# The first pair's convolutions and the class token's chain, interleaved with the involution's strips

## What was changed

In the first pair only, TensorE does two convolutions ahead (`FIRST_AHEAD`) and then one more in each of the first six strips, as the looped pairs already do with five; ScalarE takes the relus in the same order. The class token's chain, which stood behind the last strip, is cut in six steps, and TensorE takes step 0 to 5 behind the work of strips 6, 7, 8, 10, 11 and 12. VectorE takes the projection's weights, the bias split and the chain's first norm behind the masks of strips 2, 3 and 4, and the chain's steps each behind the masks of the strip that follows TensorE's. ScalarE's GELU of the class token stands before the copy of the twelfth strip. The instructions of the steps are the same as before.

```diff
+        FIRST_AHEAD = 2
+        CLS_STRIPS = (6, 7, 8, 10, 11, 12)
...
             def involution(j, norm2=True):
-                if norm2:
-                    relus(j, range(CONV_AHEAD))
+                ahead = CONV_AHEAD if norm2 else FIRST_AHEAD
+                relus(j, range(ahead))
...
-                        if norm2 and CONV_AHEAD + g < NCONV:
-                            relus(j, (CONV_AHEAD + g,))
+                        if ahead + g < NCONV:
+                            relus(j, (ahead + g,))
...
                         act.wait_ge(s_app, at(j, NG, q + 1))
 
+                        if not norm2 and g == CLS_STRIPS[5]:
+                            act.wait_ge(s_setup, 35)
+                            for h in range(NH):
+                                last = nc.scalar.activation(ccol[:, 2 + h:3 + h], pa[:, 0, 4 + h:5 + h],
+                                                            ACT.Gelu_apprx_tanh, bias=b1t[:, h:h + 1])
+                            last.then_inc(s_setup, 1)
...
-            def involution(j):
+            def first_involution(j):
+
                 for g in range(NG):
                     for u in range(2):
                         mask_taps(j, g, u)
-
+                    if g == 2:
+                        dve.wait_ge(s_load, N_SETUP_LOADS)
+                        projection_weights()
+                    if g == 3:
+                        split_bias()
+                    if g == 4:
+                        cls_norm(11, crow, cxn)
+                    if g - 1 in CLS_STRIPS:
+                        class_token(CLS_STRIPS.index(g - 1))
+                class_token(5)
...
+            def class_token(step):
+                if step == 0:
+                    pe.wait_ge(s_y3, at((0, 0), NCONV, NCONV))
+                    pe.wait_ge(s_load, N_SETUP_LOADS)
+                    pe.wait_ge(s_setup, 18)
+                    nc.tensor.transpose(pa[0:64, 0, 0:1], cxn, const("ident", 1)[:, 0:1]).then_inc(s_setup, 1)
+                if step == 1:
+                    pe.wait_ge(s_setup, 20)
+                    mm(pa[0:1, 0, 0:192], ccol[0:64, 0:1], wqkv[0:64, :, :].rearrange("p a d -> p (a d)"),
+                       start=True, stop=True).then_inc(s_setup, 1)
+                if step == 2:
+                    pe.wait_ge(s_setup, 23)
...
+                if step == 3:
+                    pe.wait_ge(s_setup, 32)
...
+                if step == 4:
+                    pe.wait_ge(s_setup, 34)
...
+                if step == 5:
+                    pe.wait_ge(s_setup, 36)
...
             def involution(j):
...
+                ahead = CONV_AHEAD if looped else FIRST_AHEAD
                 if not looped:
-                    for n in range(NCONV):
+                    for n in range(ahead):
                         conv(j, n)
-                    pe.wait_ge(s_y3, at(j, NCONV, NCONV))
...
-                        if looped and CONV_AHEAD + k < NCONV:
-                            conv(j, CONV_AHEAD + k)
+                        if ahead + k < NCONV:
+                            conv(j, ahead + k)
...
+                    if not looped and k in CLS_STRIPS:
+                        class_token(CLS_STRIPS.index(k))
```

More of the change, by code:

```diff
@@ L740, in first @@
                 act.wait_ge(s_bn3, 1)
-                relus((0, 0))
                 involution((0, 0), norm2=False)
[L744 to L748, removed]
                 for q in range(LQ):
@@ L902, in cls_norm @@
                 nc.vector.tensor_scalar(dst, dst, cst1[:, 3:4], None, ALU.mult).then_inc(s_setup, 1)
[L904 to L935, removed]
@@ new lines, in class_token @@
+            def class_token(step):
+                if step == 0:
+                    after(19)
+                    nc.vector.tensor_copy(ccol[0:64, 0:1], pa[0:64, 0, 0:1]).then_inc(s_setup, 1)
+                if step == 1:
+                    after(21)
+                    nc.vector.tensor_copy(cqkv, pa[0:1, 0, 0:192])
+                    nc.vector.tensor_copy(ck.rearrange("p (e j) -> p e j", e=2),
+                                          pa[0:1, 0, 64:128].rearrange("p (j e) -> p e j", e=2)).then_inc(s_setup, 1)
+                    after(22)
+                    nc.vector.scalar_tensor_tensor(ctmp, cqkv[:, 0:64], 1.0, cqkv[:, 64:128], ALU.mult, ALU.mult,
+                                                   accum_out=cst1[:, 4:5]).then_inc(s_setup, 1)
+                if step == 2:
+                    after(24)
+                    nc.vector.tensor_scalar(P0[:, :], pa[:, 1, 0:64], GAMMA ** -128.0, None, ALU.mult)
+                    nc.vector.scalar_tensor_tensor(ch2, cqkv[:, 128:192], cst1[:, 4:5], crow,
+                                                   ALU.mult, ALU.add).then_inc(s_setup, 1)
+                    cls_norm(25, ch2, cxn2)
+                if step == 3:
+                    after(33)
+                    nc.vector.tensor_copy(ccol[0:64, 1:2], pa[0:64, 0, 0:1])
+                    nc.vector.tensor_tensor(cbase, ch2, cxn2, ALU.add).then_inc(s_setup, 1)
+                if step == 5:
+                    after(37)
+                    nc.vector.tensor_tensor(cy, pa[0:1, 0, 64:128], b2t[0:1, :], ALU.add)
+                    nc.vector.tensor_tensor(w_cls[:, :], pa[0:1, 1, 64:65], brt[0:1, :], ALU.add).then_inc(s_setup, 1)
+                    after(38)
+                    nc.vector.tensor_copy(wt[0:1, :, 0:1].rearrange("p u c -> p (u c)"),
+                                          w_cls[:, :].broadcast_to([1, 2])).then_inc(s_setup, 1)
+                    after(39)
@@ L962, in first @@
             def first():
[L963 to L967, removed]
+                first_involution((0, 0))
                 for q in (0, 1, 2):
@@ L1235, in fill, with class_token @@
                 last.then_inc(s_xt, 1)
+            def class_token(step):
+                if step == 0:
+                    pe.wait_ge(s_y3, at((0, 0), NCONV, NCONV))
+                    pe.wait_ge(s_load, N_SETUP_LOADS)
+                    pe.wait_ge(s_setup, 18)
+                    nc.tensor.transpose(pa[0:64, 0, 0:1], cxn, const("ident", 1)[:, 0:1]).then_inc(s_setup, 1)
+                if step == 1:
+                    pe.wait_ge(s_setup, 20)
+                    mm(pa[0:1, 0, 0:192], ccol[0:64, 0:1], wqkv[0:64, :, :].rearrange("p a d -> p (a d)"),
+                       start=True, stop=True).then_inc(s_setup, 1)
+                if step == 2:
+                    pe.wait_ge(s_setup, 23)
+                    for u in range(2):
+                        last = mm(pa[64 * u:64 * u + 64, 1, 0:64], ck, cqkv[:, 128:192], start=True, stop=True)
+                    last.then_inc(s_setup, 1)
+                if step == 3:
+                    pe.wait_ge(s_setup, 32)
+                    nc.tensor.transpose(pa[0:64, 0, 0:1], cxn2, const("ident", 1)[:, 0:1]).then_inc(s_setup, 1)
+                if step == 4:
+                    pe.wait_ge(s_setup, 34)
+                    for h in range(NH):
+                        mm(pa[:, 0, 4 + h:5 + h], w1t[0:64, 128 * h:128 * h + 128], ccol[0:64, 1:2],
+                           start=True, stop=True)
+                    mm(pa[0:1, 1, 64:65], ccol[0:64, 1:2], wrt[:, :], start=True, stop=True).then_inc(s_setup, 1)
+                if step == 5:
+                    pe.wait_ge(s_setup, 36)
+                    for h in range(NH):
+                        last = mm(pa[0:1, 0, 64:128], ccol[:, 2 + h:3 + h], w2t[:, h, :],
+                                  start=(h == 0), stop=(h == NH - 1))
+                    last.then_inc(s_setup, 1)
             def involution(j):
@@ L1493, in _, with first @@
             pe.wait_ge(s_setup, 5)
[L1495 to L1524, removed]
+            def first():
+                involution((0, 0))
                 pe.wait_ge(s_setup, 39)
@@ L1527, in class_token @@
                 pe.wait_ge(s_tab, 32)
-            def first():
-                involution((0, 0))
-                class_token()
                 pe.wait_ge(s_strd, at((0, 0), NG, NG))
```

## The program it belongs to

```python
def tok(x, ...):                                   # the involution
    y = relu(batch_norm(einsum('oc,bchw->bohw', conv1_w, x) + conv1_b))
    wdyn = einsum('ok,bkhw->bohw', conv2_w, y) + conv2_b          # nine taps per pixel
    out = einsum('bckhw,bkhw->bchw', unfold3x3(x), wdyn)
    return out.reshape(b, h * w, c)

h = tok(x, ...)
h = concatenate([broadcast(cls_tok), h], axis=1)
h = h + retention(layernorm(h), W_Q, W_K, W_V)
h = h + routed_ffn(layernorm(h), wr, br, w1, b1, w2, b2)          # gelu(h @ w1 + b1) @ w2 + b2
```

## Baseline

| what | value |
|---|---|
| time, median of 3 runs | 688.64 us (684.56 to 689.47) |
| profiled execution: its own time, its span | 685.93 us, 684.1 us |
| TensorE busy (matmul) | 565.2 us, 83% of the span |
| VectorE busy | 513.6 us, 75% |
| GpSimd busy | 361.6 us, 53% |
| ScalarE busy | 341.1 us, 50% |
| mean granted TensorE clock | 0.933 of full speed |
| loads of X (256 KB each), issue to landing, median | 4.7 us |

### Its profile

How to read it: one execution, slowest core, us unless ns; L and a number is a source line. 1 busy time by engine, 2 the same in 40 slices (tenths; PEclk the granted TensorE clock), 3 DMA queues, 4 the chain that set the end, 5 groups by cost and what they waited for, 6 DMA issues and landing times. The chain is left out here.

```text
span 684.1 us, 21481 instructions
## 1 busy us (share of the span) xinstructions
PE 565.2 (83%) x8664; PEld 443.5 (65%) x8664; DVE 513.6 (75%) x1179; ACT 341.1 (50%) x652; POOL 361.6 (53%) x255
## 2 busy tenths in 40 slices
PE   3894289999887989999887989899887989874686
PEld 2483168767765768767766768757765777653565
DVE  1145948977788878966888879966898789867666
ACT  3752323447556734457466724466556632342334
POOL 0000834789516735799327545899138346889000
PEclk9997559999999999999999999999999999987779
DMA  6226010101161421001160511001160410000005
GB/s 201 118 80 155 6 61 3 63 4 38 51 139 24 128 60 66 3 2 49 50 151 22 137 33 64 2 3 59 59 132 3 94 33 3 2 2 1 1 2 124
DMA packets 77669, 38.09 MB, mean 56 GB/s; under 512 B 69382, under 2 KB 76166, under 8 KB 76294
## 3 DMA queue, kind: packets, MB, share of 16 engines
q1 hardware_dynamic: 77314, 36.02, 20.0%
q10 hardware_dynamic: 260, 0.72, 0.3%
HBM read 19.95 MB, written 16.78 MB: 54 GB/s over the span
## 5 line engine op out<-in xcount | busy, mean ns | idle before, releaser
L482 POOL TENSOR_TENSOR st<-st,half 128x16 f32<-128x16 f32 x32 | 96.3, 3011 | 17.9 <-DVE st L777 17.5
L509 POOL TENSOR_TENSOR qk<-terms 128x256 f32<-128x256 f32 x64 | 46.8, 732 | 107.9 <-DVE terms L960 107.9
L705 ACT ACTIVATE terms<-ps,b1t 128x512 f32<-128x512 f32 x128 | 80.7, 683 | 36.7 <-PE ps L1437 36.7
L662 ACT ACTIVATE V<-pa 128x256 f32<-128x256 f32 x61 | 23.5, 385 | 131.7 <-DVE terms L960 114.8
L477 POOL TENSOR_TENSOR xn<-X,st 128x1024 f32<-128x1024 f32 x23 | 43.8, 1904 | 80.9 <-DVE st L770 80.8
L805 DVE TENSOR_TENSOR taps<-ps,cst 126x320 f32<-126x320 f32 (+1 forms) x104 | 45.6, 479 | 48.4 <-PE ps L1266 48.2
L1437 PE MATMUL ps<-xT,w1t 64*128 64x256 f32 x512 | 80.1, 436 | 0.0
L1469 PE MATMUL pa<-w2t,terms 128*64 128x64 f32 x2048 | 76.9, 230 | 0.0
L1303 PE MATMUL pa<-wproj,xT 64*128 64x192 f32 x488 | 58.4, 358 | 19.4 <-ACT V L662 17.6
L1469 PEld LDWEIGHTS pa<-w2t,terms 128*64 128x64 f32 x2048 | 74.1, 146 | 0.0
L958 DVE TENSOR_TENSOR terms<-pa,cos_t 128x512 f32<-128x512 f32 x61 | 42.1, 691 | 22.7 <-PE pa L1303 21.1
(11 more groups left out here) (178 smaller groups left out, 1245.8 us busy)
## 6 DMA issues: line engine op xcount, KB each, us to landing
X<-h_scratch SPq DMA_DIRECT2D x32, 256.0 KB, 4.7
out_dram<-yraw SPq DMA_DIRECT2D x32, 256.0 KB
h_scratch<-strip SPq DMA_DIRECT2D x48, 160.0 KB, 1.8
sq<-in_x_dram SPq DMA_DIRECT2D x7, 1024.0 KB, 5.0
yraw<-in_x_dram SPq DMA_DIRECT2D x1, 1024.0 KB, 7.4
cos_t<-in_position_tables_dram SPq DMA_DIRECT2D x1, 1024.0 KB, 4.9
sin_t<-in_position_tables_dram SPq DMA_DIRECT2D x1, 1024.0 KB, 7.1
cst<-in_small_constants_dram ACTq DMA_DIRECT2D x1, 695.5 KB
```

Source lines behind the costliest of these rows:

```text
L482: nc.gpsimd.tensor_tensor(st[:, q, 4, :], st[:, q, 3, :], half[:, 0:2 * CQ], ALU.pow).then_inc(s_rstd, 1)
L509: nc.gpsimd.tensor_tensor(o[:, :, 0, :, :], a[:, :, 0, :, :], b[:, :, 0, :, :], ALU.subtract)
L705: nc.scalar.activation(hid[:, k % 2, h, :, :], ps[:, 2 * (k % 2):2 * (k % 2) + 2, 256 * h:256 * h + 256], ACT.Gelu_apprx_tanh, bias=b1t[:, ...
```

## A guess before measuring

TensorE bounds the strips, GpSimd's roots count: 3.5 us won, 7.8 lost, so loads of X come 4.3 later at 62.2; plus 12.6 gives roots at 74.8 against 74.40, 0.4 us lost. Predicted 688.5 us, range 683 to 692.

## Measured

Run time went down by 0.5%.

| | before | after |
|---|---|---|
| time, median of 20 runs each | 688.59 us | 685.32 us |
| ratio, 95% interval | | 0.995 (0.9926 to 0.9973) |
| profiled execution: its time, its span | 685.93, 684.1 us | 681.22, 679.4 us |

The account below looks back on a forecast made before the run.

Parts of the forecast that it names:

- the sum: Layer norm's roots on GpSimd: 62.2 + 12.6 = 74.8 against 74.40, so 0.4 us lost, later pairs untouched.
- the side case: Among the strips: if the waits hide better than thought, up to 4 us are won, 684.5.
- What gates the end of the first pair's involution: In the layer norm, GpSimd's row of roots at 74.40 counts, 16.45 us behind the first load of X.
- The convolutions fill TensorE's waits for the relus: Before the first strip: six moved convolutions hold 7.0 us of TensorE; taking them in between puts strips about 3.5 us ahead.
- The chain among the strips gives that back: Among the strips, each chain step waits for VectorE to mask a strip first; estimated 7.8 us more for the strips.
- the activation table's load of 1.28 us: In the chain, this load, hidden so far, now stands before the twelfth strip's copy.
- With VectorE free the third quarter's load gates the roots: Layer norm: third quarter there some 10 us behind the first issue, sum and first variance 2.6 more; 12.6 to the roots.
- The strongest way to slower: Waits among the strips make TensorE's clock fall to half, costing about 8 us, ending at 697; slower overall 0.06.

## Afterwards

### Why the prediction was right in its range and half wrong in its sum

The prediction was no change: 688.5 us, within 683 to 692, 0.87 on within 1%. The kernel took 685.32 us, 0.5% under before. The range and the chances held, but the sum, which said that the roots come 0.4 us later, was off by 3.4 us of theirs. The range held in part by its width: single executions of the kernel before ran from 684.17 to 693.25 us. What came is the side case that the prediction named, that the waits hide better than it thought and up to 4 us are won. Point by point:

- **What gates the end of the first pair's involution: right.** The prediction named GpSimd's row of roots in the layer norm, and took an us of theirs for an us of the kernel. In the profiles they came at 74.40 before and 71.44 after, 3.0 us earlier, and the medians differ by 3.3; when the change ran again it was 2.3 and 1.3. With the convolutions alone moved they came 2.8 us earlier and the medians differed by 2.2; with the chain alone moved 1.3 us later, and 1.9.
- **The convolutions fill TensorE's waits for the relus: right.** 3.5 us were forecast; the seventh strip opened at 36.44 instead of 40.26, 3.8 us earlier, and moving the convolutions alone brought the loads of X 3.1 us forward and the time to 0.9968 of before (0.9951 to 0.9986).
- **The chain among the strips gives that back: right in kind, too large in size.** 7.8 us were forecast for the steps, an estimate without a split. From the seventh strip's opening to the last strip's copy it took 15.95 us before (40.26 to 56.21) and 21.25 after (36.44 to 57.69): 5.3 us. This is the term that failed. The six openings behind the seventh strip came 0.1, 0.8, 1.2, 0.0, 0.7 and 1.3 us later than the 2.09 us of before each, and the last part took 1.1 us more. The prediction put the activation table's load of 1.28 us in front of the twelfth strip's copy; but that load ran from 54.50, while TensorE was still applying that strip's taps (from 54.52), so that most of it was hidden: before the change the copy came 0.82 us behind the start of that work, so by this distance 0.8 us of the load passed in a wait that was there anyway. With the six steps behind the strips the same stretch took 15.95 us again, so the 5.3 us are theirs. So the loads of X came 1.5 us later (57.95 to 59.44), not 4.3.
- **With VectorE free the third quarter's load gates the roots: right, a little too long.** 12.6 us from the first load to the roots were forecast; measured were 12.0 after the change, 12.0 with the chain alone moved and 12.1 with the steps behind the strips, against 16.45 before and 16.76 with the convolutions alone, where the chain still stood in front of the first sum.
- **The strongest way to slower did not come.** It was that the waits make TensorE's clock fall to half among the strips, for some 8 us, a price for which the prediction gave no working. The clock did not fall among the strips: it was granted at 1.00 in each stretch of 10 us from 10 to 50 us, and fell in the one after, when the strips had ended.

The main cause of the measured outcome: the convolutions fill TensorE's idle time and put the strips 3.8 us ahead, and the chain's move earns a little less than it costs: it brings the roots 4.45 us nearer to the first load of X (16.45 to 12.0), because VectorE no longer comes out of the chain into the first sum, and it lengthens the strips, behind which that load stands, by 5.3 us. 3.8 + 4.45 - 5.3 is the 3.0 us that the roots gained.

The runs show the same of the two parts alone. With only the convolutions moved the kernel took 0.9968 of the time before (0.9951 to 0.9986). The chain alone among the strips made it slower, just clear of the noise (1.0024, 1.0002 to 1.0045), though it freed VectorE just as much. With the convolutions and the early VectorE work kept in between, and only the steps that go from TensorE to VectorE and back put behind the strips, the kernel took 679.44 us (0.988, 0.9845 to 0.9916; 5.2 us under before when only executions with a mean granted TensorE clock of about 0.931 are compared, two of its four): the steps then ran beside the last store and the loads of X, ended at 60.87, before X was there, and cost the strips nothing. With the weights, the bias split and the first norm behind the strips as well, 4.5 us in the trace of before (54.92 to 59.46), the chain ended only at 64.71, 9.9 us behind the first load, and gated the first sum.

Not settled: the profiled pair of executions differs by 4.7 us in span, 1.7 more than the roots. In the trace of before the clock is at 0.50 until 101 us, in that of after only until 89 (columns as in the windows above; of before):

```profile
98.00:100.00 2.00, 2.00 (x16) 2.00 (x16) 0.56 (x2) 0.18 (x1) 0.76 (x2) 0.50 0.00 0
102.00:104.00 2.00, 2.00 (x38) 1.64 (x34) 1.59 (x6) 0.01 (x1) 0.37 (x1) 1.00 0.00 0
```

The same of after:

```profile
88.00:90.00 2.00, 2.00 (x12) 1.24 (x8) 0.92 (x2) 0.08 (x1) 0.00 (x0) 0.55 0.00 0
90.00:92.00 2.00, 0.70 (x9) 0.66 (x8) 0.53 (x3) 0.87 (x2) 1.41 (x2) 1.00 0.00 0
```

The 1.7 us arose in that stretch: the next load of images came at 118.96 before and at 114.32 after, 4.6 us earlier, and behind it the two executions keep that distance to the end (4.7), so the later pairs were untouched. When the change ran again its clock was still at 0.50 at 98 us, so the early return is not in every execution of the change. Whether the change makes it more frequent is open, and so is why it came: 10 of the 30 executions of the change had a mean granted clock of 0.936 or more, and 4 of the 22 of the kernel before that ran beside its last ten.

### What to carry to other kernels

Before work is put in between other work, ask what wait it would otherwise run beside: here the chain of small steps already had a free place, beside the store and reload of the strips, and only the part in front of it that TensorE has no share in (weights, bias split, first norm) had to move. A chain that hands over between two in-order engines can cost a wait at each step when it stands among saturated work: here 5.3 us for six steps, in 3.1 of which TensorE idled for the answer to the step before (0.33, 0.91, 0.51, 0.43 and 0.96). And if a change consists of two moves, time each alone: one may be paying for the other.

### What the runs showed of the hardware

- TensorE's clock came back from the lower level (0.50, 1.2 GHz) to full at quite different times for the same work. Its transposes began again at 80.89 before and at 77.93 after the change, and the clock was full at 102 and at 90; when the change ran again they began at 78.62, and it was full from 100.
- A store of one strip of 128 KB landed 1.7 us after its issue in the traces of before and after, 2.6 and 3.7 us in two others, and the loads of X waited for it. The Trainium skill, "DMA: Bandwidth & Descriptors", section "Anatomy of one DMA — SWDGE (gpsimd) path", puts most of a fixed cost of about 2 us, for a DMA issued from GpSimd, down to the receipt from the target memory. These stores were issued from SyncE, so that figure is not theirs, and no run here shows why two of them landed later.
- A small VectorE instruction took five times its usual time beside GpSimd's large ones. Before the change two of the layer norm's four means on 128 x 16 values took 0.85 us, while GpSimd was centring two quarters of 128 x 1024 values (69.05 to 72.96):

```profile
68.80 0.17 DVE L770 TENSOR_SCALAR st<-st 128x16 f32<-128x16 f32 x1
...
69.05 3.91 POOL L477 TENSOR_TENSOR xn<-X,st 128x1024 f32<-128x1024 f32 x2 [5.17 <-DVE st L770]
...
70.13 0.85 DVE L770 TENSOR_SCALAR st<-st 128x16 f32<-128x16 f32 x1
...
70.98 1.06 ACT L656 ACTIVATE sq<-xn 128x1024 f32<-128x1024 f32 x1 [4.62 <-POOL xn L477]
...
72.14 0.85 DVE L770 TENSOR_SCALAR st<-st 128x16 f32<-128x16 f32 x1
...
76.71 0.18 DVE L777 TENSOR_SCALAR st<-st 128x16 f32<-128x16 f32 x1
```

  The first of the two ended at 70.98, when the centring of the first quarter had ended and released ScalarE. Together they held VectorE 1.4 us longer than two means of 0.17. After the change, with the sums spaced by the loads, each mean took 0.17 or 0.18. Beside GpSimd's row of roots (74.40 to 87.97) VectorE's small instruction kept its 0.18, at 76.71. The Trainium skill, "SBUF — State Buffer", section "Who interferes with whom", says that VectorE and GpSimd share a port pair which whoever issues first holds for the whole instruction, and that `tensor_scalar` is among the operations that can need it. The trace agrees for the centring: 0.85 us beside it, to its end, and 0.17 without.
